# One round of two steps in a Perceiver layer: weighing moved ahead of the scores, the spread of the maximum between the two

## What was changed

In each round TensorE's order was keys, turn, scores, spread, weigh; it becomes keys, turn, weigh, spread, scores. The work, the buffers, the semaphores and the order on every other engine stay. In the rounds behind the last scores the order is what it was. `unit` is the unit that is weighed (negative in the first four rounds, when there is none), `complete` the pair whose maximum is complete (only in even rounds).

```diff
                 if 0 <= complete < NB * NP:
                     turn_top(complete)
+                if unit >= 0:
+                    weigh(2 * unit)
+                    weigh(2 * unit + 1)
+                if 0 <= complete < NB * NP:
+                    spread_top(complete)
                 if 2 * r < TOTAL:
                     for t in steps:
                         scores(t)
-                if 2 * r < TOTAL and complete >= 0:
-                    spread_top(complete)
-                if unit >= 0:
-                    weigh(2 * unit)
-                    weigh(2 * unit + 1)
-                if 2 * r >= TOTAL and 0 <= complete < NB * NP:
-                    spread_top(complete)
                 for item in G.items(r):
```

## What the kernel has to compute

```
x   = x + xattn(layernorm(x), ctx, ctx, Wq, bq, Wk, bk, Wv, bv, Wo, bo)
q   = query @ Wq + bq          # 16 heads of 64; query 4 x 128 x 512
k   = key @ Wk + bk            # key = value = ctx, 4 x 2048 x 512
v   = value @ Wv + bv
weights = softmax(q k^T / 8)   # over the 2048 context rows
out = (weights v) @ Wo + bo
x   = x + self_attention(layernorm(x)); x = x + expert_attention(layernorm(x))
```

## Where the time went without the edit

| | us |
|---|---|
| median of three runs | 1373.46 |
| profiled execution, its own time | 1371.43 |
| its span in the trace | 1369.6 |
| TensorE (PE) busy | 1320.4 (96%) |
| VectorE (DVE) busy | 891.1 (65%) |
| ScalarE (ACT) busy | 496.4 (36%) |
| matmuls of the scores, L1226 | 133.8 |
| matmuls of the weighing, L1261 | 139.7 |
| mean granted clock of TensorE | 0.99 of full speed |

### Its profile

How to read it: one execution, slowest core, us unless ns; L and a number is a source line. 1 busy time by engine, 2 the same in 40 slices (tenths; PEclk the granted TensorE clock), 3 DMA queues, 4 the chain that set the end, 5 groups by cost and what they waited for, 6 DMA issues and landing times.

```text
span 1369.6 us, 22355 instructions
## 1 busy us (share of the span) xinstructions
PE 1320.4 (96%) x9196; PEld 1091.7 (80%) x9196; DVE 891.1 (65%) x1280; ACT 496.4 (36%) x686; POOL 174.9 (13%) x140
## 2 busy tenths in 40 slices
PE   6999999989999999999999999999999988899999
PEld 5888888878878887788788878878787876788887
DVE  6528854695467458835764696457655557979779
ACT  4326522453145216513441363136213455421210
POOL 2211100230010003200100140011000500000030
PEclk9999999999999999999999999999999999899999
DMA  8201100230020005000200050010001321124300
GB/s 297 76 26 35 34 11 8 85 125 10 9 72 13 11 9 189 26 3 9 74 18 3 21 191 11 3 56 21 1 3 62 124 94 32 54 70 147 100 1 31
DMA packets 41731, 74.10 MB, mean 54 GB/s; under 512 B 5696, under 2 KB 11856, under 8 KB 40608
## 3 DMA queue, kind: packets, MB, share of 16 engines
q1 hardware_dynamic: 40720, 70.28, 15.5%
q0 software_dynamic: 912, 2.41, 0.5%
HBM read 69.53 MB, written 3.15 MB: 53 GB/s over the span
## 4 chain that ended last, share of the span: by engine, by line
PE 86%; DVE 11%; issue 2%; DMA 1%; ACT 0%; SPq 0%; DVEq 0%
PE b_ps L1185 26%; PE b_ps L1209 19%; PE b_ps L483 9%; PE b_ps L1226 9%; PE b_ps L1261 9%; PE b_ps L406 3%; PE b_ps L509 3%; DVE b_mx L1524 3%; PE b_ps L1195 2%; PE b_ps L1287 2%; PE b_ps L1241 1%; DVE b_prob L1542 1%; DVE b_ctxT L1441 1%; DVE b_mx L1531 1%; DVE b_mx L1529 1%
## 5 line engine op out<-in xcount | busy, mean ns | idle before, releaser
L1185 PE MATMUL b_ps<-wv,b_ctxT 128*128 128x512 f32 x1536 | 358.4, 393 | 11.1 <-DVE b_ctxT L1441 11.1
L1209 PE MATMUL b_ps<-b_ctxT,wk 128*128 128x512 f32 x1536 | 366.9, 394 | 1.2 <-DVE x L1466 1.2
L1185 PEld LDWEIGHTS b_ps<-wv,b_ctxT 128*128 128x128 f32 x1536 | 288.0, 189 | 74.3 <-issue 14.7
L1209 PEld LDWEIGHTS b_ps<-b_ctxT,wk 128*128 128x128 f32 x1536 | 285.8, 188 | 68.4 <-issue 8.3
L1391 ACT ACTIVATE b_kst<-b_ps,b_bkT 128x512 f32<-128x512 f32 x128 | 87.9, 687 | 508.2 <-PE b_ps L1209 508.0
L1458 DVE COPY b_V<-b_ps 128x512 f32<-128x512 f32 x128 | 88.3, 691 | 218.1 <-PE b_ps L1185 218.1
L1542 DVE TENSOR_TENSOR b_prob<-b_prob,b_ps 128x2048 f32<-128x2048 f32 x64 | 143.5, 2283 | 57.6 <-PE b_ps L1241 57.6
L1261 PE MATMUL b_ps<-b_prob,b_V 128*64 128x128 f32 x2048 | 139.7, 279 | 0.2 <-issue 0.2
L1408 ACT ACTIVATE b_prob<-b_prob 128x2048 f32<-128x2048 f32 x64 | 122.4, 1914 | 42.7 <-DVE b_prob L1542 42.7
L1402 ACT COPY b_prob<-b_ps 128x1024 f32<-128x1024 f32 x128 | 124.2, 1015 | 35.7 <-PE b_ps L1226 35.6
L1226 PEld LDWEIGHTS b_ps<-b_q,b_kst 64*128 64x128 f32 x2048 | 120.3, 187 | 20.3 <-issue 18.1
(11 more groups left out here) (206 smaller groups left out, 1197.7 us busy)
## 6 DMA issues: line engine op xcount, KB each, us to landing
b_ctx_raw<-in_ctx SPq DMA_DIRECT2D x15, 1024.0 KB, 6.7
b_wo<-in_Wo SPq DMA_DIRECT2D x8, 1024.0 KB, 4.9
stage<-in_Wk SPq DMA_DIRECT2D x30, 256.0 KB, 2.8
stage<-in_Wv SPq DMA_DIRECT2D x28, 256.0 KB, 3.0
b_ctx_raw<-in_self_w SPq DMA_DIRECT2D x4, 1024.0 KB, 5.4
t_raw<-in_q_proj SPq DMA_DIRECT2D x16, 256.0 KB, 4.4
t_raw<-in_k_proj SPq DMA_DIRECT2D x16, 256.0 KB, 3.3
t_raw<-in_v_proj SPq DMA_DIRECT2D x16, 256.0 KB, 3.7
```

Of the source, the lines that this page charges most:

```text
L1185: mm = nc.tensor.matmul(ps[:, G.bank[item]], ctxT[:, a, k, n * P:(n + 1) * P], wv[:, w, k], start=m == 0, stop=m == len(terms) - 1)
L1209: mm = nc.tensor.matmul(ps[:, G.bank["k", t]], wk[:, i % 2, w, k], ctxT[:, a, k, s * BANK:(s + 1) * BANK], start=m == 0, stop=m == len(ter ...
```

## A guess before measuring

TensorE, busy 1320.4 of 1369.6 us, was taken to bound the kernel, so only waits could move. About 4.5 us gained and 3.6 us lost gave net 1 us less: 1372.5 us, range 1369 to 1376.5.

## Timing with the edit

New time over old: 1.0053, so slower.

The changed kernel takes 1379.03 us (1378.85 to 1381.98, four runs) against 1372.76 us (1371.75 to 1374.89, four runs) of the kernel before, run beside it: a ratio of 1.0053, 95% interval 1.0042 to 1.0065. It is about 6.3 us slower; 1372.5 us was predicted, with 1376.5 us as the upper bound. The profiled executions took 1378.95 and 1371.43 us.

The account below looks back on a forecast made before the run.

Parts of the forecast that it names:

- TensorE bounds the loop and only waits can move: Whole loop: TensorE is busy 1320.4 of 1369.6 us; the change removes no work, so only waits can change.
- A gain of about 4.5 us: TensorE's waits in the loop: shorter waits of scores and turn, and delays the rows don't list, sum to about 4.5 us.
- 2 of the 3.8 us that the turn waits: Turn: weighing ends earlier in odd rounds, the maximum finishes about 0.6 us sooner, saving 2 of 3.8 us.
- 2.5 us of the scores' waits: Scores, 2 us more behind their keys: the 1.5 us wait for ScalarE's copy goes, plus perhaps 1 us of unlisted delays.
- the wait of 7.6 us of the spread stays: Between turn and spread: weighing covers VectorE's column maximum as well as scores did, so three waits, 7.6 us, stay.
- The wait of the weighing for its output bank: Even rounds: weighing right behind the turn waits 0.7 us for the freed bank, four times, 2.8 us lost.
- The other term of the loss: First even round with a spread: nothing is weighed yet, the spread waits bare, 0.8 us lost once.
- the sentence that ScalarE, 36% busy, keeps microseconds of slack: ScalarE: slots of scores and exponentials keep microseconds of slack at 36% busy.
- The strongest way to the other side: VectorE gets no lead: nine turns keep 3.8 us, weighing waits 0.7 us behind each and some others; about 1380 us.

## Afterwards

### Why the prediction was wrong

The loop goes in rounds of two steps. In every round TensorE makes keys and scores and weighs the values; in every second, even round it also turns the running maximum of a finished pair of heads (the turn), and after VectorE's column maximum hands the result to all partitions (the spread). The change puts the weighing ahead of the spread and the scores.

That TensorE bounds the loop and only waits can move held. TensorE's busy time is 1320.4 us before and 1320.8 after, and its waits in the loop and at its end grew by 6.2 us between two profiles that lie 7.6 us apart (1.1 us of that is a wait ahead of the loop). By the medians the kernel became 6.3 us slower.

A gain of about 4.5 us was forecast: 2 of the 3.8 us that the turn waits, and 2.5 us of the scores' waits. The size for the turn held: away from the batch boundaries its waits fell from 3.8 to 1.9 us. The five of 0.2 us and one of 0.7 us went; three of 0.65 us stayed at 0.63. The scores' listed waits fell by 1.2 us, from 2.3 to 1.1. With the odd rounds changed alone the kernel took 1365.35 us against 1372.98, 7.6 us less; TensorE's listed waits explain 3.5 us of that, and the clock may be another 1.7 us.

That the wait of 7.6 us of the spread stays was wrong: it fell to 3.0 us, but only because turn, weighing and keys had already waited for the same late VectorE at the batch boundaries.

The wait of the weighing for its output bank was the right mechanism and mis-sized: four waits of 0.7 us, 2.8 us, were forecast. Four of 0.8 us came away from the boundaries, and three more, 2.2 us, at the batch boundaries where VectorE is late: 5.4 us in all. The other term of the loss held: the first even round with a spread, in which nothing is weighed yet, took 9.11 us from keys to keys where it had taken 8.34: 0.8 us, as forecast.

The step that failed is the sentence that ScalarE, 36% busy, keeps microseconds of slack; by it the forecast put the price of later scores at nothing. That share is an average. In the even round two ahead of each batch boundary ScalarE copies the scores, casts four context chunks and two weights (about 3.1 us), and then exponentiates and copies keys. In the kernel before it had one gap of 0.6 us between its copies of this round's scores and those of the next. In the changed kernel the scores came 2.2 us later, counted from the start of the round's keys (8.5 us against 6.3; weighing and spread now stand between turn and scores). ScalarE idled 3.2 us and began all of this late. Over the whole kernel its idle time ahead of the copies of scores rose from 35.7 to 175.7 us, and that ahead of the exponentials fell from 42.7 to 0.0 us: no exponential waited for its input any more, each began right behind ScalarE's work ahead of it. The page after:

```profile
L1400 ACT COPY b_prob<-b_ps 128x1024 f32<-128x1024 f32 x128 | 123.7, 1018 | 175.7 <-PE b_ps L1226 175.7
...
L1406 ACT ACTIVATE b_prob<-b_prob 128x2048 f32<-128x2048 f32 x64 | 122.9, 1922 | 0.0
```

**The main cause.** Scores that come later in the even rounds make ScalarE late, and at the three batch boundaries VectorE's sums, residual and maximum hand that on to TensorE: its waits there went from 2.55 us each to 3.3 us at the first and 4.67 us at the two others. Putting the old order back in 4 of the 64 rounds, those in which ScalarE casts four context chunks right behind its copies, brought 6.9 us back (1372.1 us against 1379.0). Leaving TensorE's order changed and only putting ScalarE's late casts ahead of its copies, into its idle time, brought 6.2 us (1372.9 us), with the weighing's waits still 5.4 us.

The bank is the second cause, and not a small one. With all even rounds in the old order the kernel took 1365.4 us, another 6.8 us less than with only the four; the weighing's waits for its bank, 4.5 us with the four, were 0.2 us then. Freeing the bank a round earlier brought only 3.2 us (1375.9 us), because VectorE's work for it then stands ahead of the late residual. The even rounds changed alone cost 13.3 us (1386.3 us against 1373.0); the odd rounds' gain of 7.6 us hid more than half of that. TensorE's clock is not a cause: it cost the loop 3.4 us in the profile before and 3.4 us in the one after.

The strongest way to the other side that the prediction named, a VectorE that doesn't get ahead so that the weighing waits behind every late turn, gave a time near the measured one (1380 us), but by luck: VectorE did get ahead in most ordinary rounds (six of nine late turns waited no more), and fell behind at the boundaries, through ScalarE.

The Trainium skill, in Perfetto Trace Analysis, section Optimization Strategy, says that a kernel can have several regimes in which the most contended engine changes over time, and that the gaps on the engine in question are to be read within the regime at hand. This case's trace agrees: ScalarE is 36% busy over the span, and has no gap at all from 532.1 to 545.8 us, up to the boundary round.

### What to carry to other kernels

When two blocks of equal length trade places on the engine that bounds, the engines fed by the block that moves back get its output later by the other block's length; look at their busiest round, not at their share of the span. If such an engine idles before the late input and has unrelated work queued behind it, put that work into the gap: in the changed kernel that alone was worth 6 us; in the kernel before, with a smaller gap, it was not measured. Try each half of a reordering by itself: the half that helped (7.6 us) was hidden by the half that hurt (13.3 us).

### What the runs showed that was not expected

The halves of the change (odd rounds alone, even rounds alone) add up almost exactly: -7.6 and +13.3 us give +5.7, and +6.3 was measured for both, although both act on the same queues.

TensorE's granted clock fell behind some of the boundary waits and not others. Kernel before, by stretch (us, then the busy time of each engine, then the granted clock as PEclk):

```profile
555.00:559.00 4.00, 4.00 (x37) 3.56 (x36) 4.00 (x3) 0.00 (x0) 1.87 (x2) 0.61 0.22 52
559.00:563.00 4.00, 4.00 (x19) 3.28 (x18) 4.00 (x4) 3.21 (x3) 0.00 (x0) 1.00 0.05 18
```

A mean of 0.61 is a stretch mostly at the lower level (0.5 of full speed, 1.2 GHz). It followed a wait of 2.55 us, and the weighing in it took 3.25 us where it takes 1.97 at the full level. At the first boundary, behind an equal wait, the kernel before kept 1.00 from 293 to 301. The changed kernel waited 4.67 us in four pieces at the boundary shown and kept 1.00 from 555 to 560; its clock fell at the first boundary (0.58 from 292 to 296) and behind a wait of 2.79 us at the loop's end. Each fall cost about 1.7 us, and the profiles of the eight kernels have between one and three of them in the loop. The Trainium skill, in TensorE: Matmul & The Clock Gate, section on the HAM clock gate, describes these same two levels, the lower one after idleness, and says that the moment of the switch isn't tied to the kernel's start; the differing outcomes at equal waits are in line with that. So a difference of 1.7 us, or twice that, between two single profiles of this kernel can be the clock alone.
